# Gates turned by VectorE and spread through memory, fillers in TensorE's prologue, bias products summed earlier

### Which function is being tuned?

```python
h = patches @ W.T + b + pos_embed
h = h + attn(layernorm(h))                      # per head: k, v normalised; out = q @ (k.T v / N) + x
x = layernorm(h)
gate_logits = x @ gate_w + gate_b               # 1024 x 16
topk_vals, topk_idx = jax.lax.top_k(gate_logits, 2)
topk_w = jax.nn.softmax(topk_vals, axis=-1)
hid = relu(einsum('bsh,ehf->bsef', x, w1) + b1) # 16 experts x 128 units
expert_out = einsum('bsef,efh->bseh', hid, w2) + b2
moe = sum(topk_w * take(expert_out, topk_idx))
h = h + layernorm(x + moe) * gamma + beta
```

### What was edited?

The gates are no longer turned on TensorE, but for image 0. GpSimd writes the sum of the gates in another order of columns, DVE transposes it in blocks of 32 by 32, four DMAs put the blocks into their places in a buffer in memory, and eight DMAs read that buffer into `gt`, one per unit, so that a row's expert is its number modulo 16 and the weights are laid out to match. On DVE, GpSimd and ScalarE the steps towards the gates of image s+1 move ahead of some work on images s+2 and s+3. TensorE gets fillers in the prologue, products of the embedding weights with themselves into a bank that is overwritten later. The two large sums for the output bias move from step 0 to the prologue on DVE.

```diff
+            def turn_gates_in_memory(k, par):
+                sp.wait_ge(gates32_ready, k)
+                wait(sp, gates_in, UN * 16 * (k - 1))
+                for a in range(P // 32):
+                    sp.dma_start(gates_turned[:, 32 * a:32 * (a + 1)].rearrange("(b i) j -> i b j", i=32),
+                                 gates32[32 * a:32 * (a + 1), :].rearrange("i (b j) -> i b j", j=32)
+                                 ).then_inc(gates_out, 16)
+                sp.wait_ge(gates_out, P // 32 * 16 * k)
+                wait(sp, y_pairs, CHUNKS * (k - 1))
+                for u in range(UN):
+                    sp.dma_start(gt[par][u * NE:(u + 1) * NE, :],
+                                 gates_turned.rearrange("(e t) j -> e (t j)", t=T)).then_inc(gates_in, 16)
...
             def step(s, par):
                 if has(s + 4):
                     load(s + 4, par)
+                if has(s + 1):
+                    turn_gates_in_memory(s + 1, 1 - par)
                 if has(s - 1):
                     store(s - 1)
...
             def weigh_experts(k):
                 pool.wait_ge(wt1_ready, k + 1)
                 pool.wait_ge(hits_ready, k + 1)
-                wait(pool, spread_ready, k)
+                if k == 1:
+                    pool.wait_ge(spread_ready, 1)
+                wait(pool, gates32_ready, k - 1)
                 nc.gpsimd.tensor_tensor(wt2[:, :], egap[:, :], wt1[:, :], ALU.mult).then_inc(wt2_ready, 1)
                 nc.gpsimd.tensor_tensor(experts(gat1), experts(hit1), per_block(wt1, NE),
                                         ALU.mult).then_inc(gats_ready, 1)
...
                 nc.gpsimd.tensor_tensor(experts(gat2), experts(hit2), per_block(wt2, NE),
                                         ALU.mult).then_inc(gats_ready, 1)
                 pool.wait_ge(gats_ready, 2 * k + 2)
-                nc.gpsimd.tensor_tensor(gates[:, :], gat1[:, :], gat2[:, :], ALU.add).then_inc(gates_ready, 1)
+                def by_place(buf):
+                    return buf[:, :].rearrange("p (j n e) -> p j n e", n=TILES, e=NE)
+                nc.gpsimd.tensor_tensor(gates[:, :].rearrange("p (e n j) -> p j n e", n=TILES, j=TT),
+                                        by_place(gat1), by_place(gat2), ALU.add).then_inc(gates_ready, 1)
...
                 n = pool_gated(g)
                 pool.wait_ge(relu_done, n)
                 wait(pool, y_pairs, (g - GRING) // 2 + 1)
-                pool.wait_ge(g_copied, 2 * s + 2)
+                if s == 0:
+                    pool.wait_ge(g_copied, 2)
+                else:
+                    pool.wait_ge(gates_in, UN * 16 * s)
                 nc.gpsimd.tensor_tensor(hg[g % GRING][:, :], rl[n % RRING][:, :], gt[par][:, tile_of(q)],
                                         ALU.mult).then_inc(gated_pool, 1)
...
                 if has(s + 2):
                     add_attention(s + 2)
-                if has(s + 3):
-                    center_tokens(s + 3)
                 if has(s + 1):
                     exp_gap(s + 1)
                     gate_sum(s + 1)
+                    weigh_experts(s + 1)
+                if has(s + 3):
+                    center_tokens(s + 3)
                 if has(s + 2):
                     shift_again(s + 2)
-                if has(s + 1):
-                    weigh_experts(s + 1)
...
             def spread_gates(k):
                 act.wait_ge(gates_ready, k + 1)
                 wait(act, g_turned, 2 * k)
-                nc.scalar.activation(spread[:, :].rearrange("p (g u) -> p g u", u=UN),
-                                     gates[:, :].unsqueeze(2).to_broadcast([P, T * NE, UN]),
-                                     ACT.Copy).then_inc(spread_ready, 1)
+                nc.scalar.activation(spread[:, :].rearrange("p (t u e) -> p t u e", u=UN, e=NE),
+                                     gates[:, :].rearrange("p (e t) -> p t e", t=T).unsqueeze(2)
+                                     .to_broadcast([P, T, UN, NE]), ACT.Copy).then_inc(spread_ready, 1)
...
                 if s == 0:
                     copy_x(1, 1, bank=1)
+                if has(s - 1):
+                    square_last(s - 1)
+                    root_last(s - 1)
                 if has(s + 3):
                     square_heads(s + 3)
                     square_tokens(s + 3)
-                if has(s - 1):
-                    square_last(s - 1)
-                    root_last(s - 1)
                 if has(s + 2):
                     root_again(s + 2)
                 if has(s + 3):
                     roots(s + 3)
                 if has(s + 2):
                     normalise_again(s + 2)
-                if has(s + 1):
-                    spread_gates(s + 1)
                 if has(s - 1):
                     scale_last(s - 1)
                 if has(s) and has(s + 1):
                     copy_y(s)
                 if has(s + 3):
                     copy_m(s + 3)
-                if has(s + 1):
-                    copy_gates(s + 1, 1 - par, 0)
-                    copy_gates(s + 1, 1 - par, 1)
...
+            def turn_gates_32(k):
+                dve.wait_ge(gates_ready, k + 1)
+                wait(dve, gates_out, P // 32 * 16 * (k - 1))
+                nc.vector.transpose(gates32[:, :], gates[:, :]).then_inc(gates32_ready, 1)
             def gate_chunk(s, par, q):
                 g = STEP * s + q
                 c = q // TILES
                 dve.wait_ge(s_done, g + 1)
                 wait(dve, y_pairs, (g - GRING) // 2 + 1)
-                dve.wait_ge(g_copied, 2 * s + q % TILES + 1)
+                if s == 0:
+                    dve.wait_ge(g_copied, q % TILES + 1)
+                else:
+                    dve.wait_ge(gates_in, UN * 16 * s)
                 if s == 0 and q == 0:
                     dve.wait_ge(nb1_ready, 1)
                 nc.vector.scalar_tensor_tensor(hg[g % GRING][:, :], ps[bank_of(g)][:, :], nb1[:, c:c + 1],
...
                 dve.wait_ge(means_ready, 1)
                 nc.vector.tensor_scalar(nw2m[:, :], w2m[:, :], -1.0 / C, None, ALU.mult).then_inc(nmeans_ready, 1)
-            def out_bias():
+            def out_bias_sums():
                 dve.wait_ge(products_ready, 1)
-                dve.wait_ge(b2_in, 16)
                 nc.vector.tensor_reduce(wbs[:, :], wb[:, :].rearrange("p (n c) -> p c n", c=C), AX_X,
                                         ALU.add).then_inc(bias_summed, 1)
                 nc.vector.tensor_reduce(wbt[:, :], wb[:, :].rearrange("p (r m c) -> p c r m", m=TURN // TILES, c=C)
                                         [:, :, :, TURN // TILES - 1], AX_X, ALU.add).then_inc(bias_summed, 1)
+            def out_bias():
+                dve.wait_ge(b2_in, 16)
                 dve.wait_ge(bias_summed, 2)
                 nc.vector.tensor_tensor(b2c[:, 0:C], wbs[:, :], b2f[:, :], ALU.add).then_inc(bias_added, 1)
                 nc.vector.tensor_tensor(b2c[:, C:2 * C], wbt[:, :], b2f[:, :], ALU.add).then_inc(bias_added, 1)
...
             mark_experts(0)
             first_weight(0)
             scale_attention(1, 1)
+            out_bias_sums()
...
                     add_gate_bias(s + 1)
                 if has(s + 2):
                     scale_attention(s + 2, par)
+                if has(s + 1):
+                    top_values(s + 1)
+                    top_gap(s + 1)
+                    top_places(s + 1)
+                    places_as_floats(s + 1)
+                if has(s - 1):
+                    add_ffn(s - 1)
+                if has(s + 1):
+                    mark_experts(s + 1)
+                    first_weight(s + 1)
                 if has(s + 3):
                     head_sums(s + 3)
                     token_sums(s + 3)
                     token_mean(s + 3)
                 if has(s + 1):
-                    top_values(s + 1)
-                    top_gap(s + 1)
+                    turn_gates_32(s + 1)
                 if has(s + 3):
                     center_heads(s + 3)
-                if has(s - 1):
-                    add_ffn(s - 1)
                 if has(s + 2):
                     statistics(s + 2, 0)
                     statistics(s + 2, 1)
...
                     token_squares(s + 3)
                 if has(s + 2):
                     scale_again(s + 2)
-                if has(s + 1):
-                    top_places(s + 1)
-                    places_as_floats(s + 1)
-                    mark_experts(s + 1)
-                    first_weight(s + 1)
...
+            def keep_busy(n):
+                for _ in range(n):
+                    nc.tensor.matmul(ps[0][:, 0:P], wt[:, :], wt[:, :], start=True, stop=True)
...
                 for j in range(TT):
-                    b = 2 * j + half
+                    b = TT * half + j
                     last = nc.tensor.transpose(ps[2 + half][:, j * P:(j + 1) * P],
                                                spread[:, b * P:(b + 1) * P], eye[:, :])
                 last.then_inc(g_turned, 1)
```

(36 more changed lines are left out.)

### Where does the old version spend its time?

How to read it: one execution, slowest core, us unless ns; L and a number is a source line. 1 busy time by engine, 2 the same in 40 slices (tenths; PEclk the granted TensorE clock), 3 DMA queues, 4 the chain that set the end, 5 groups by cost and what they waited for, 6 DMA issues and landing times.

```text
span 599.5 us, 10953 instructions
## 1 busy us (share of the span) xinstructions
PE 576.8 (96%) x3204; PEld 295.8 (49%) x3204; DVE 428.6 (71%) x1370; ACT 338.8 (57%) x943; POOL 399.6 (67%) x393
## 2 busy tenths in 40 slices
PE   5589999999999999999999999999999999999996
PEld 4465354545536454553645555364554535444453
DVE  5868979494977949497694949769494976747363
ACT  2465455647566564756656485664638566565461
POOL 2439567693958769495876948587594857768471
PEclk9999999999999999999999999999999999999999
DMA  6000000101001010100101000010100000000000
GB/s 214 19 19 1 1 1 2 36 1 36 1 2 36 1 37 1 34 3 2 36 1 36 1 28 10 2 37 1 36 2 19 1 2 19 1 19 1 18 2 35
DMA packets 6091, 11.24 MB, mean 19 GB/s; under 512 B 1041, under 2 KB 1682, under 8 KB 5906
## 3 DMA queue, kind: packets, MB, share of 16 engines
q1 hardware_dynamic: 5570, 10.24, 5.1%
q10 hardware_dynamic: 432, 0.32, 0.2%
q0 software_dynamic: 32, 0.00, 0.0%
HBM read 6.37 MB, written 4.19 MB: 18 GB/s over the span
## 4 chain that ended last, share of the span: by engine, by line
PE 87%; DVE 2%; issue 2%; POOL 1%; ACT 0%; POOLq 0%; ACTq 0%; DVEq 0%
PE ps L1140 35%; PE py L1153 33%; PE ps L1099 3%; PE ps L1054 2%; PE ps L1077 2%; PE py L1160 2%; PE ps L1109 2%; PE ps L1034 2%; PE ps L1175 1%; PE py L1175 1%; PE ps L1201 1%; PE ps L1090 1%; POOL hg L412 1%; PE ps L1045 1%; PE ps L1067 0%
## 5 line engine op out<-in xcount | busy, mean ns | idle before, releaser
L412 POOL TENSOR_TENSOR hg<-rl,gt 128x512 f32<-128x512 f32 x192 | 237.0, 1276 | 50.1 <-ACT rl L572 50.1
L841 DVE SCALAR_TENSOR_TENSOR hg<-ps,nb,gt 128x512 f32<-128x512 f32 x320 | 220.9, 744 | 30.6 <-PE ps L1140 22.9
L1140 PE MATMUL ps<-xs,w1f 64*128 64x512 f32 x1024 | 225.5, 593 | 0.4 <-ACT rl L572 0.2
L1153 PE MATMUL py<-hg,w2s 128*64 128x512 f32 x960 | 211.8, 594 | 0.0
L572 ACT ACTIVATE rl<-ps,b1s 128x512 f32<-128x512 f32 x192 | 131.7, 687 | 89.5 <-PE ps L1140 89.0
L1140 PEld LDWEIGHTS ps<-xs,w1f 64*128 64x128 f32 x1024 | 106.0, 187 | 108.0 <-issue 100.2
L1153 PEld LDWEIGHTS py<-hg,w2s 128*64 128x64 f32 x960 | 67.3, 137 | 131.1 <-issue 131.1
L686 DVE TENSOR_TENSOR hin<-ps,posb 128x512 f32<-128x512 f32 x16 | 11.0, 687 | 89.3 <-PE ps L1034 89.3
L473 ACT ACTIVATE sq<-hc 128x512 f32<-128x512 f32 x16 | 10.1, 631 | 86.1 <-DVE hc L707 86.1
L398 POOL TENSOR_TENSOR yg<-yn,vectors_sb 128x512 f32<-128x512 f32 x15 | 19.1, 1271 | 47.0 <-ACT yn L562 47.0
L517 ACT ACTIVATE xn<-h,shift,rstd 128x64 f32<-128x64 f32 x128 | 44.1, 427 | 2.9 <-POOL shift L386 1.5
(11 more groups left out here) (117 smaller groups left out, 654.1 us busy)
## 6 DMA issues: line engine op xcount, KB each, us to landing
xin<-in_patches SPq DMA_DIRECT2D x16, 256.0 KB, 2.6
out<-res SPq DMA_DIRECT2D x15, 256.0 KB, 2.0
w1f<-in_w SPq DMA_DIRECT2D x1, 1024.0 KB, 7.5
w2f<-in_w SPq DMA_DIRECT2D x1, 512.0 KB, 4.0
posb<-in_pos SPq DMA_DIRECT2D x1, 256.0 KB, 3.9
out<-end_res SPq DMA_DIRECT2D x2, 128.0 KB, 1.7
fixed_sb<-in_fixed ACTq DMA_DIRECT2D x1, 140.0 KB
vectors_sb<-in_vectors ACTq DMA_DIRECT2D x1, 104.0 KB, 3.4
```

The source lines that it names most:

```text
L412: nc.gpsimd.tensor_tensor(hg[g % GRING][:, :], rl[n % RRING][:, :], gt[par][:, tile_of(q)], ALU.mult).then_inc(gated_pool, 1)
L841: nc.vector.scalar_tensor_tensor(hg[g % GRING][:, :], ps[bank_of(g)][:, :], nb1[:, c:c + 1], gt[par][:, tile_of(q)], ALU.max, ALU.mult).th ...
L1140: nc.tensor.matmul(ps[bank_of(g)][:, :], w1f[rows, c * P:(c + 1) * P], xs[par][rows, :], start=True, stop=True).then_inc(s_done, 1)
L1153: last = nc.tensor.matmul(py[tile * C:(tile + 1) * C, :], w2s[:, c * C:(c + 1) * C], hg[(g + tile) % GRING][:, :], start=c == 0, stop=c == ...
```

### How long did it take before?

| | before |
|---|---|
| median of 3 runs | 602.15 us (601.95 to 602.32) |
| the profiled execution: time / span | 601.81 us / 599.5 us |
| granted TensorE clock, mean | 0.998 |
| TensorE busy | 576.8 us, 96% |
| DVE busy | 428.6 us, 71% |
| GpSimd busy | 399.6 us, 67% |
| ScalarE busy | 338.8 us, 57% |
| chain that ended last | TensorE 87%, DVE 2%, issue 2%, GpSimd 1% |
| the hidden layer's pieces (L1140), start to start in two steps | 289.11 and 324.23 us |
| a load of 512 KB (w2f), issue to landing | 4.0 us |
| stores of 256 KB (res), issue to landing | 2.0 us |

### What did the forecast say?

TensorE was taken to bound the kernel, with 87% of the span. From 602.15 us, 15.5 us for the transposes and 1.5 us for prologue and bias were subtracted, giving 585.2 us, range 580.5 to 590.5 us.

### What happened to the run time?

Faster: a run takes 2.6% less time than it did.

The changed kernel takes 586.67 us (median of four runs, 586.35 to 587.04) where the kernel before took 602.24 us in the same session: a ratio of 0.9735 with a 95% interval of 0.9714 to 0.9756. Run once more on another occasion it took 586.83 us. The profiled execution took 587.04 us with a span of 585.2 us and a mean granted clock of 0.997. The medians differ by 15.6 us, the two profiled executions by 14.8 us in time and by 14.3 us in span. What follows is read from the spans; no row explains the 1.3 us between the spans and the medians.

The account below looks back on a forecast made before the run.

Parts of the forecast that it names:

- the term of the transposes: On TensorE, eight gate transposes removed per batch: 1.04 us each in 15 later batches, 15.5 us gained.
- TensorE bounds the kernel: TensorE has 87% of the span, no wait of note from batch 1; instructions taken off there are gained in full.
- The round trip through memory: Gates through DVE transpose, store and eight loads: some 10 us, fitting in about 12 us, gates summed about 5 us earlier.
- Seven PSUM banks: Between TensorE and the gated chunks: a further cushion if the gates come late through memory; no size given.
- The strongest way to a slower kernel: Memory trip some 17 us, gates 2 to 3 us late each batch, 15 x 2.3 us back, about 620 us; slower: 0.07.
- Prologue and bias: Before the steady batches: fillers' gain and delay, bias sums on DVE and TensorE's bias wait, counted as 1.5 us gained.
- the fillers: On TensorE in the prologue: halve about 8 us of products, 3 to 4 us gained; first embedding delayed up to 3 us.
- The bias sums in the prologue: On DVE in the prologue: cost about 1 us, while 0.4 us of TensorE's wait for them goes.

### Why was the prediction right, and where its terms were off?

The forecast was 585.2 us in a range of 580.5 to 590.5, with faster at 0.91; measured were 586.67 us. The direction and the main cause were right: the gain is the time that TensorE no longer spends on gate transposes, on an engine that has no idle time from image 1 on. That the number came out within 1.5 us is in part luck. Of the 17.0 us forecast as gain the traces show 14.3, and nearly all that is missing lies in the term of the transposes; the medians show 15.6.

**TensorE bounds the kernel, and what is taken off it is gained in full.** Right. In the changed kernel a step takes 34.29 us instead of 35.13. With eight transposes of a tile put back on TensorE for nobody, while all else stayed changed, a step took 35.17 us and the kernel 600.13 us, 13.5 us more than 586.67. That is the main cause of the result, by far. In that run the new order of the other engines and ScalarE's freed time were still there, and the step was as long as before; so neither is a source of the gain in a step. The 2.1 us between that run and the kernel before (602.24) leave room for prologue and bias, 1.55 us by the traces.

**The transposes are worth 1.04 us a step, 15.5 us in all.** This term was mis-sized. 1.04 us is the busy time of the group of eight, from the start of the first to the modelled end of the last. What they cost is the time from their start to the start of the next work, 0.88 us in the trace of before (321.13 to 322.01) and in the run with the eight put back (319.43 to 320.31). By the trace the gain is 0.83 us in step 0 and 11.94 us in the steps after it, 12.8 us in all, 2.7 less than the forecast. The Trainium skill says in Perfetto Trace Analysis, section Identifying the Most-Contended Engine, that matmul busy time is not a good measure of how close a kernel is to the roofline, because matmuls are pipelined. Here it was no good measure of what a group costs either, with 1.04 us busy against 0.88 us of pace.

**The round trip through memory takes some 10 us and fits.** Right: in one step of the changed kernel it took 8.6 us, with about 4.5 us to spare. The forecast had the issues too short (1.6 and 3.1 us; they took 1.75 and 3.81) and the landings too long (2.5 us each; they took 1.5 and 2.3). But the trip fits only because of the new order. That order brings the summed gates from 11.3 to 5.8 us after the start of the combine, 5.5 us earlier, where about 5 had been forecast. With the order of before on DVE, GpSimd and ScalarE, and the gates through memory, the kernel took 596.86 us: 10.2 of the 15.6 us were gone. The rows show a loop there, from the last gated piece to the summed gates to memory and through the next 20 gated pieces, of 34.7 us, longer than TensorE's 34.3, and DVE starts on the pieces 0.12 us after the last load has landed.

**Seven PSUM banks are a further cushion.** Hardly. In the run with the old order DVE's first gated piece came 2.7 us after the start of the hidden layer instead of 1.4 us (288.70 after 286.01, against 283.06 after 281.67), 1.3 us late, and TensorE's hidden layer took 14.92 us instead of 14.00; so 0.9 of the 1.3 us came through. DVE needs 13.3 of those 14.0 us for its pieces, and has little to catch up with.

**The strongest way to a slower kernel was a trip of 17 us.** That did not occur. Such a loss needs no 17 us trip: with the gates summed 5.5 us later a trip of 8 to 9 us was already too long for the loop. It did not make the kernel slower than before, since the loop only reached 34.7 to 34.8 us a step, against 35.13.

**Prologue and bias, 1.5 us for all.** The total was met, its parts were not. The forecast named 3 to 4 us gained by the fillers, up to 3 and about 1 lost, and 0.4 gained on the bias; these add up to anything from 0.6 us lost to 3.4 us gained, so 1.5 was a choice near the middle. By the traces the changed kernel reached the hidden layer of image 1 2.38 us earlier. Of that, 1.09 us stand at the combine of image 0 (58.91 against 57.82), 0.46 are a shorter wait of TensorE for the bias, and 0.83 are the transposes of step 0. So the term is 1.55 us, and the experiments take it apart:

- The fillers give 2.4 us. Without them the kernel took 589.77 us, 3.1 us more, and its first gated piece came 2.4 us later; the four products of the attention took 2.08 us instead of 1.16. That is the difference of TensorE's two levels, 1.2 and 2.4 GHz, by the durations; the profile records a granted clock of 1.00 in the first 36 us with fillers and without, so its record does not show it. With fillers TensorE worked without a gap from 4.13 us on, through six fillers and the embeddings of two images, and the next six fillers took 1.50 us where the first had taken 2.93. Without them it waited between its groups and was at the lower pace until about 36 us. The fillers cost 1.5 us on the first embedding, which is contained in the 2.4: its sum starts at 8.80 us with them, 7.30 without. The forecast said up to 3.
- The bias sums in the prologue cost 0.1 us instead of 1, since DVE waits for GpSimd for 2.19 us at the place where they stand. Against the kernel before, TensorE's way to the bias product became 0.46 us shorter, as forecast (0.4). But the move is worth more than that: with the sums back in step 0 the kernel took 588.40 us, 1.7 us more, because the new order, which puts the gates first, brings DVE to the sums late, and TensorE then waits 1.8 us longer.
- The new column order of the gates cost something that the forecast did not see. ScalarE's spread for image 0, still needed in the prologue, took 2.09 us instead of 1.05, and TensorE waited 1.71 us for it. With the gates of image 0 in the plain order it took 1.06 us, and the kernel 586.23 us against 586.83 us for the changed kernel beside it.

The parts undone one by one give more than the whole (13.5, 3.1 and 1.7 us against 15.6), and the traces show why: two of them made good what the rest of the change would have cost. Of the 1.8 us of the bias only 0.46 are a gain over the kernel before. And without fillers the changed kernel would have had its first gated piece 1.3 us later than the kernel before (44.92 against 43.62), 0.7 us of it by the spread; the other 0.6 us were not traced, and are no more than the prologue differs between executions.

### What carries over to other kernels?

On a pipelined TensorE, size the removal of a group by the distance from its start to the start of what follows, not by its busy time. Before a short path on the bounding engine is replaced with a long one through memory, write down the loop that it closes from one step to the next, and compare its length with the pace; here the reordering that shortened the loop kept 10.2 of the 15.6 us. Work that moves into a prologue belongs where the engine waits for another one; there it was almost free. An idle time that a trace shows ahead of a weight load is not one of the products, which may still be running: measure such a wait from start to start, against a step in which nothing waits.

### What did the runs show of the hardware?

- A read pattern doubled an activation: a 128x1024 output from a 128x128 tile took 1.05 us while it read neighbouring or repeated float32 values, and 2.09 us when it read every eighth value (32 bytes apart). The Trainium skill has a cause that fits, in SBUF — State Buffer, section Door 1: The DMA port swizzle: each access that crosses to a new 16-byte line pays a penalty, so that a stride of 4 float32 is the most that is free. The measured patterns agree with it; strides between them were not tried.
- Small DVE operations with two inputs in SBUF ended 0.08 to 0.14 us after the GpSimd operation beside them. An addition of 128x128 took 0.85 us, from 41.73 to 42.58, while GpSimd's ran until 42.44; the same addition takes 0.29 us elsewhere. A bias step of 128x64 took 1.02 us, from 69.62 to 70.64, while GpSimd's addition ran until 70.56, and 0.23 us without it. The Trainium skill, in GPSIMD Engine Reference, section 1. Specifications, says that GpSimd shares its SBUF interfaces with VectorE and that this means contention with VectorE instructions that have two SBUF inputs; these rows agree.
- Four stores of 16 KB in pieces of 128 bytes landed in 1.5 us each, from the start of the issue, and eight loads of 64 KB in 2.3 us; stores of 256 KB took 2.1 us here. Of the trip's 8.6 us, 5.6 us are the time in which SyncE issues the twelve DMAs (1.75 and 3.81 us), more than any landing.
